# Attention and mixture-of-experts block on one core: routing placed in the score tail, expert tiles from the last value product on, shared chunks between them, roots in one operation

## The chip, the cores and the metric

The kernel runs on one core of a Trainium2 chip. The metric is device time in microseconds (us), the median of several executions. The engines are TensorE (PE: matmuls and transposes into eight PSUM banks), VectorE (DVE), ScalarE (ACT), GpSimd (POOL) and SyncE (SP: it only issues transfers here). Each works through its own instructions in order and waits on semaphores.

## The reference

```python
x = hidden                                   # 4 x 512 tokens of 256
q, k, v = x @ Wq.T, x @ Wk.T, x @ Wv.T       # rope on q and k, 16 heads of 16
attn = softmax(q k^T / 4) v                  # per head, 512 x 512 scores
mem_out = elu1(q) (elu1(k)^T v) / denom      # linear attention over the same v
x = layernorm(x + (g * mem_out + (1 - g) * attn) @ Wo.T)
cw = top-2 of softmax(x @ gate_weight.T)     # 8 experts, renormalised
y  = sum over the 2 experts e of cw_e * (silu(x wg_e^T) * (x wu_e^T)) wd_e^T   # width 176
y += (silu(x sg^T) * (x su^T)) sd^T          # shared expert, width 352
x = layernorm(x + y)
```

## The kernel before, in words

**Score loop.** Iteration `i`, unit `u` (16 units each) is a time slot; batch 3 is the last of four. Groups of four heads (16 groups `G`, four for each batch) pass twice: in slot (G, u) PE forms a 128x512 score block (L785) whose row maximum DVE takes (L1462); 32 units later (`LAG`) PE forms it again with the maximum subtracted (L803), ACT takes the exponential (L989) and, six units on, PE multiplies four blocks by the values (`value_product`, L769). So iterations 16 and 17 hold only the second pass: the *score tail*. The last value product is in slot (18, 2). The dictionaries `WEIGHTS`, `ROUTING` and `FINISH...` place every other step in a slot by hand, and every engine runs through the slots in the same order.

**Weights.** All feed-forward weights become pairs of half-precision parts: ACT or DVE writes the high part (`w_high`, L1047 on ACT, L1510 on DVE) and DVE the rest (`w_low`, L1516). They come through one raw buffer, so a load waits for the pieces of the one before it.

**First routing** (batches 0 to 2, `ROUTING`, slots (16, 0) to (17, 6)): softmax over experts, two choices, positions by a matmul (`pos`, L720), one-hot rows, and a list of tokens for each of 31 tiles by 24 matmuls (`idx`, L728). PE does `pos` and `idx` in its place in the slot order: the score matmuls behind them wait. Then POOL gathers token rows for the first six tiles (L1130).

**Shared expert.** Twelve *chunks* (batch, third of the width): `feature_chunk` runs twelve 512-column matmuls (L752: six for the gate, six for the up product), silu on ACT (L937), the product on DVE (L1309), its high part on ACT (L947) and the rest on POOL (L1119). Nine chunks are placed behind the last value product (`EARLY_AT`), the other three in steps -2 to 0 of the tile loop. Sixteen `down` pieces (nine matmuls, L830) add their result to `x_sb`.

**Finish of batch 3** (`FINISH_LAST`): transposes, output projection (L708), layer norm, router logits, between the nine chunks.

**Tile loop.** 46 tiles of 128 token rows, 31 of the first routing and 15 of the second. In step `k` PE does `t_gu` of tile k (L855), `t_ht` of k-1 (L868), `t_xt` of k+2 (L842) and `t_y` of k-2 (L880). Each lies in one PSUM bank and ends in ACT and DVE work: silu (ACT L966) and product (DVE L1545) before the next `t_gu`; high part (ACT L959, L973) and rest (DVE L1537, L1551) for the transposes; a copy (ACT L981) and a store by SP for `t_y`. The second routing runs inside steps -2 to 15.

**End.** `fetch` gathers a token's two expert rows (POOL, L1143), `combine` adds them (DVE L1559) and takes mean and variance (L1565, L1566), ACT takes the root (L1097), DVE scales the row (`norm`, L1573) and SP stores it. Twelve token tiles are combined from step 38 on, the last four after the last tile's store.

## Time and profile before

| | us |
|---|---|
| median of 3 runs | 537.63 (537.3 to 538.62) |
| the profiled execution | 536.66 |
| its span, first to last instruction | 534.8 |
| busy PE / DVE / ACT / POOL | 452.7 / 370.6 / 326.7 / 232.2 |

The span is 1.86 us shorter than the profiled execution's time. Busy time of PE is a sum over stages with different limits, and its matmuls take twice as long where the chip grants it 1.2 GHz in place of 2.4.

### The profile page before, as it was taken

What the parts mean: (1) busy time and instruction counts of PE and PEld (TensorE: products, weight loads), DVE (VectorE), ACT (ScalarE), POOL (GpSimd) and SP (SyncE); (2) the same over time, 40 slices, a digit from 0 to 9 for tenths busy, and PEclk for the clock granted to TensorE, in tenths of its full rate; (3) what the DMA queues carried; (4) which work ended last, traced back from release to release, by engine and by line L of the source; (5) the groups of instructions that cost most, each with busy time, mean ns of one, the idle gap of its engine ahead of it and who ended that gap; (6) DMA issues with size and microseconds to landing.
All of it is one profiled execution on the core that took longest, in us unless ns stands there. A gap on an engine that the chain in (4) does not pass through costs nothing.

```text
span 534.8 us, 8911 instructions
## 1 busy us (share of the span) xinstructions
PE 452.7 (85%) x2690; PEld 240.7 (45%) x2690; DVE 370.6 (69%) x855; ACT 326.7 (61%) x652; POOL 232.2 (43%) x248
## 2 busy tenths in 40 slices
PE   5479899999999999998989749987999999967630
PEld 2225344435444444453344113553788866644420
DVE  1878988777987689885988972445667544448656
ACT  0624797688986798865867436465434455557830
POOL 6128943574545663321222015354523244467413
PEclk9959999999999999997999769997999999996755
DMA  5999090703319015194030103410233344445423
GB/s 187 112 121 276 5 117 23 98 3 52 41 43 144 2 35 56 32 133 161 3 136 1 40 2 94 100 40 21 59 93 88 86 117 115 118 134 173 129 95 102
DMA packets 36480, 45.34 MB, mean 85 GB/s; under 512 B 6107, under 2 KB 32315, under 8 KB 36091
## 3 DMA queue, kind: packets, MB, share of 16 engines
q1 hardware_dynamic: 32691, 34.54, 31.7%
q0 software_dynamic: 3744, 10.23, 7.8%
q8 instruction: 24, 0.39, 0.3%
q14 instruction: 21, 0.17, 0.1%
HBM read 21.75 MB, written 10.22 MB: 60 GB/s over the span
## 4 chain that ended last, share of the span: by engine, by line
PE 59%; DVE 15%; ACT 6%; DMA 6%; POOL 5%; issue 5%; SPq 2%; ACTq 0%; POOLq 0%; DVEq 0%
PE bank L769 9%; PE bank L785 9%; PE bank L803 8%; PE bank L855 6%; PE bank L752 4%; PE bank L880 4%; PE bank L830 3%; PE bank L624 3%; DVE x_sb L1559 3%; DMA linear<-wguT 2%; SPq L545 2%; PE bank L619 2%; POOL work L1160 2%; PE bank L708 2%; DMA stack<-work 2%
## 5 line engine op out<-in xcount | busy, mean ns | idle before, releaser
L1462 DVE TENSOR_REDUCE mx<-bank 128x1 f32<-128x512 f32 x256 | 164.1, 683 | 33.5 <-PE bank L785 32.8
L989 ACT ACTIVATE probs_w<-bank 128x512 f32<-128x512 f32 x256 | 143.4, 599 | 57.5 <-PE bank L803 56.9
L785 PE MATMUL bank<-stack 96*128 96x512 bf16 x256 | 97.8, 396 | 12.1 <-DMA stack<-work 10.7
L803 PE MATMUL bank<-stack 99*128 99x512 bf16 x256 | 97.6, 395 | 5.5 <-ACT probs_w L989 4.8
L769 PE MATMUL bank<-probs_w,v_sb 128*32 128x512 f32 x512 | 71.0, 628 | 1.3 <-ACT probs_w L989 1.1
L855 PE MATMUL bank<-work,stack 128*128 x276 | 52.7, 328 | 16.2 <-DVE stack L1545 13.4
L785 PEld LDWEIGHTS bank<-stack 96*128 96x128 bf16 x256 | 25.6, 100 | 69.4 <-DVE mx L1462 37.4
L1545 DVE SCALAR_TENSOR_TENSOR stack<-bank,stack 128x176 f32<-128x176 f32 x46 | 15.7, 342 | 46.8 <-ACT stack L966 46.7
L803 PEld LDWEIGHTS bank<-stack 99*128 99x128 bf16 x256 | 25.0, 100 | 43.3 <-ACT probs_w L989 26.8
L880 PE MATMUL bank<-probs_w,stack 88*128 x276 | 41.6, 291 | 0.8 <-DVE stack L1551 0.8
L855 PEld LDWEIGHTS bank<-work,stack 128*128 128x128 f16 x276 | 25.8, 100 | 35.8 <-issue 24.7
L1143 POOL DMA_INDIRECT stack<-y_rows,slot_sb x32 | 30.8, 962 | 25.6 <-DMA y_rows<-stack 12.8
L752 PE MATMUL bank<-xT_sb,work 128*128 128x512 f16 (+1 forms) x144 | 35.1, 398 | 7.3 <-POOL xT_sb L1199 5.0
L966 ACT ACTIVATE stack<-bank 128x176 f32<-128x176 f32 x46 | 14.6, 316 | 41.6 <-PE bank L855 41.6
L1187 POOL CAST mpart<-mneg 16x128 bf16<-16x128 f32 x16 | 4.5, 280 | 80.8 <-DVE mneg L1266 80.8
L1160 POOL TENSOR_TENSOR work<-work,cs_sb 128x1024 f32<-128x1024 f32 x12 | 28.0, 2352 | 23.1 <-ACT work L927 23.1
L880 PEld LDWEIGHTS bank<-probs_w,stack 88*128 88x128 f16 x276 | 28.7, 104 | 5.7 <-issue 1.3
L1173 POOL TENSOR_TENSOR c_tok<-c_tok,mem_tok 128x256 f32<-128x256 f32 x16 | 12.4, 774 | 39.5 <-DVE c_tok L1275 39.5
L1309 DVE SCALAR_TENSOR_TENSOR v_sb<-bank,v_sb 128x512 f32<-128x512 f32 (+1 forms) x12 | 8.3, 690 | 29.8 <-PE bank L752 18.2
L752 PEld LDWEIGHTS bank<-xT_sb,work 128*128 128x128 f16 (+1 forms) x144 | 15.4, 110 | 24.6 <-issue 5.6
L1130 POOL DMA_INDIRECT pq_sb<-x_rows,idx_sb x16 | 15.3, 958 | 24.0 <-PE bank L842 23.3
L488 POOL TENSOR_TENSOR linear<-work 128x1024 f32<-128x1024 f32 (+1 forms) x8 | 15.8, 1970 | 20.0 <-ACT work L1063 14.6
(183 smaller groups left out, 830.8 us busy)
## 6 DMA issues: line engine op xcount, KB each, us to landing
stack<-work SPq DMA_DIRECT2D x96, 128.0 KB, 5.5
y_rows<-stack SPq DMA_DIRECT2D x46, 128.0 KB
linear<-wguT SPq DMA_DIRECT2D x2, 1760.0 KB, 9.1
xT_sb<-xT SPq DMA_DIRECT2D x4, 512.0 KB, 7.2
x_sb<-x SPq DMA_DIRECT2D x1, 2048.0 KB, 16.1
x_rows<-x_sb SPq DMA_DIRECT2D x4, 512.0 KB, 5.7
out<-x_sb SPq DMA_DIRECT2D x16, 128.0 KB, 1.7
linear<-wdT SPq DMA_DIRECT2D x1, 1408.0 KB
```

The source lines that it names most:

```text
L624: ins = nc.tensor.matmul(dst[:, 0:S], w[:, k, c * P:(c + 1) * P], xT_sb[:, b, k, :], start=(k == 0), stop=(k == HC - 1))
L752: ins = nc.tensor.matmul(dst[0:R, :], wpair[c][:, jw, first + f * P:first + f * P + R], xpair[b][:, jx, c, :], start=(c == 0 and p == 0), ...
L769: ins = nc.tensor.matmul(ps_o[32 * h:32 * h + 32, :], v_sb[:, b % 2, t, (G % GB) * HG + h, :], probs[:, (HG * m + h) % 8, :], start=(t == ...
L785: nc.tensor.matmul(banks[max_bank(n)][:, :], qk[0:KS, 0, i % RING, h, t * P:(t + 1) * P], qk[0:KS, 1, i % RING, h, :], start=True, stop=Tr ...
L803: nc.tensor.matmul(banks[bank][:, :], qk[0:KS + 3, 1, j % RING, h, t * P:(t + 1) * P], qk[0:KS + 3, 0, j % RING, h, :], start=True, stop=T ...
L830: ins = nc.tensor.matmul(ps_ys, hid[0:R, NS * b + f, jh, t * P:(t + 1) * P], wsd_sb[0:R, jw, f, :], start=(f == 0 and p == 0), stop=(f == ...
L855: ins = nc.tensor.matmul(ps_gu[:, 0:GU], xg[j % 2][:, jx, c, :], wpair[c][:, jw, bass.ds(expert[j] * GU, GU)], start=(c == 0 and p == 0), ...
L880: ins = nc.tensor.matmul(ps_y, ht[j % 2][0:FH, jh, k, :], wpair[3][0:FH, jw, bass.ds(expert[j] * (2 * H) + k * H, H)], start=(k == 0 and p ...
L989: nc.scalar.activation(probs[:, n % 8, :], banks[score_bank(n)][:, :], ACT.Exp, scale=SCALE)\
L1143: nc.gpsimd.indirect_dma_start(fetched[n % OUT_RING][k], None, y_rows[0:(FIRST_TILE[r] + TILE_BOUND[r]) * P, :], bass.IndirectOffsetOnAxis ...
L1160: ins = nc.gpsimd.tensor_tensor(prod[:, 2 * n:2 * n + 2, :], rot[w], cs_sb[:, n, :].unsqueeze(1).broadcast_to([P, HC, S]), ALU.mult)
L1462: nc.vector.tensor_reduce(mx[:, i % 2, h * TILES + t:h * TILES + t + 1], banks[max_bank(n)][:, :], AX_X, ALU.max)\
```

## The change

Weights are cut into seven loads in another order and all but the down weights (piece 6) are converted in iterations 13 to 15; every high part is now ACT's. The first routing stays in the score tail, its steps one to ten slots later, and its one-hot rows compare with a half-precision table. No chunk is placed before the tile loop: chunks (split into `shared_gate` and `shared_up`) stand in steps -2 to 4, 33, 35 and 37, the finish of batch 3 in steps -1 to 7, the second routing in 8 to 23. All PE work of these that goes through a generator bank uses bank 7 alone, and each opens only when the one before has been read. The tail's scores use three banks in place of five. The high part of the hidden chunk moves from ACT to POOL, just before the rest. The final roots of the first twelve token tiles are taken by one operation after the loop, those of the last four one by one; the scaling of odd tiles moves from DVE to ACT.

```diff
-WPIECES = (4, 4, 1, 4)
+WPIECES = (2, 1, 2, 2, 2, 2, 4)
+WRAW = (0, 4 * FS, 4 * FS + NS * H, 0, 4 * FS + NS * H, 0, 0)
...
 EARLY_AT = [
-    (18, 4), (18, 4), (18, 7), (18, 11), (18, 11), (19, 3), (19, 3), (19, 8), (19, 10),
 ]
...
-FINISH_LAST = {
-    "ct0": (0, 10), "ct1": (0, 12), "wo0": (0, 12), "wo1": (1, 1), "ln_sqrt": (1, 2), "ln_apply": (1, 2),
-    "xt0": (1, 4), "xt1": (1, 9), "logits": (1, 11), "x_high0": (2, 0), "x_high1": (2, 10),
+LAST_FINISH = {
+    1: ("ct0", "ct1"), 2: ("wo0", "wo1"), 3: ("ln_sqrt", "ln_apply"), 5: ("xt0", "xt1"), 6: ("x_high0", "x_high1"), 7: ("logits",),
 }
...
 WEIGHTS = {
-    ("w_high", 0): ((13, 6), (13, 10), (13, 12), (14, 5)), ("w_low", 0): ((13, 13), (14, 3), (14, 14), (14, 15)),
-    ("w_high", 1): ((15, 14), (16, 2), (16, 5), (16, 13)), ("w_low", 1): ((16, 6), (16, 12), (16, 12), (17, 9)),
-    ("w_high", 2): ((18, 2),), ("w_low", 2): ((18, 7),),
-    ("w_high", 3): ((19, 12), (20, 2), (20, 4), (20, 6)), ("w_low", 3): ((20, 0), (20, 4), (20, 6), (20, 8)),
+    ("w_high", 0): ((13, 2), (13, 3)), ("w_low", 0): ((13, 4), (13, 5)), ("w_high", 1): ((13, 5),), ("w_low", 1): ((13, 7),),
+    ("w_high", 2): ((13, 7), (13, 9)), ("w_low", 2): ((13, 9), (13, 11)),
+    ("w_high", 3): ((13, 14), (14, 0)), ("w_low", 3): ((14, 1), (14, 3)),
+    ("w_high", 4): ((14, 10), (14, 12)), ("w_low", 4): ((14, 12), (14, 14)),
+    ("w_high", 5): ((15, 0), (15, 2)), ("w_low", 5): ((15, 3), (15, 5)),
 }
...
 ROUTING = {
-    ("centre", 0): (16, 0), ("expert_exp", 0): (16, 2), ("weigh", 0): (16, 3), ("top0", 0): (16, 4), ("top1", 0): (16, 5),
-    ("shares", 0): (16, 6), ("pos", 0): (16, 8), ("bases", 0): (16, 9), ("experts", 0): (16, 10), ("picked", 0): (16, 11),
-    ("slots", 0): (16, 12), ("hi_hot", 0): (16, 14), ("lo_hot0", 0): (16, 15), ("lo_hot1", 0): (17, 1), ("lo_hot2", 0): (17, 3),
-    ("idx", 0): (17, 6),
+    ("centre", 0): (16, 1), ("expert_exp", 0): (16, 2), ("weigh", 0): (16, 3), ("top0", 0): (16, 4), ("top1", 0): (16, 6),
+    ("shares", 0): (16, 8), ("pos", 0): (16, 11), ("bases", 0): (16, 12), ("experts", 0): (16, 13), ("picked", 0): (16, 15),
+    ("slots", 0): (17, 1), ("hi_hot", 0): (17, 3), ("lo_hot0", 0): (17, 5), ("lo_hot1", 0): (17, 7), ("lo_hot2", 0): (17, 9),
+    ("idx", 0): (18, 0),
 }
 LAST_ROUTING = {
-    -2: ("centre",), -1: ("expert_exp", "weigh"), 1: ("top0",), 3: ("top1",), 5: ("shares",), 7: ("pos",), 8: ("bases",),
-    9: ("experts",), 10: ("picked",), 11: ("slots",), 12: ("hi_hot",), 13: ("lo_hot0",), 15: ("idx",),
+    8: ("centre",), 9: ("expert_exp",), 10: ("weigh",), 11: ("top0",), 12: ("top1",), 13: ("shares",), 15: ("pos",), 16: ("bases",),
+    17: ("experts",), 18: ("picked",), 19: ("slots",), 20: ("hi_hot",), 21: ("lo_hot0",), 23: ("idx",),
 }
-DOWN_AT = {b: range(1 + TILES * b, 1 + TILES * (b + 1)) for b in range(B)}
-LATE_CHUNKS_AT = (-2, -1, 0)
-FETCH_AT = [36, 36, 37, 37, 38, 39, 40, 41, 42, 43, 44, 45]
+DOWN_AT = {0: (3, 5, 7, 9), 1: (11, 13, 15, 17), 2: (31, 32, 34, 36), 3: (38, 39, 40, 41)}
+LATE_CHUNKS_AT = (-2, -2, -1, -1, 0, 1, 2, 3, 4, 33, 35, 37)
+FETCH_AT = range(34, 34 + NT - TILES)
+COMBINE_LAG = 3
 
 
 def after_loop():
 
-    order = []
+    order = [("w_high", (len(WPIECES) - 1, p)) for p in range(WPIECES[-1])]
     for k in range(-2, NR + 2):
+        order += [("w_low", (len(WPIECES) - 1, k + 2))] if k + 2 < WPIECES[-1] else []
         for kind, j in (("t_gu", k), ("t_ht", k - 1), ("t_xt", k + 2), ("t_y", k - 2)):
             if 0 <= j < NR:
                 order.append((kind, j))
         if XRING <= k + 2 + XRING < NR:
             order.append(("t_gather", k + 2 + XRING))
+        if k == -1:
+            order.append(("ot", NG - 1))
+        order += [(name, B - 1) for name in LAST_FINISH.get(k, ())]
         order += [(name, 1) for name in LAST_ROUTING.get(k, ())]
-        order += [("chunk", EARLY + n) for n, at in enumerate(LATE_CHUNKS_AT) if at == k]
+        order += [(part, EARLY + n) for n, at in enumerate(LATE_CHUNKS_AT) if at == k for part in ("shared_gate", "shared_up")]
         order += [("down", b * TILES + t) for b in range(B) for t, at in enumerate(DOWN_AT[b]) if at == k]
-        for lag, kind in ((0, "fetch"), (2, "combine"), (3, "norm")):
+        for lag, kind in ((0, "fetch"), (COMBINE_LAG, "combine")):
             order += [(kind, n) for n, at in enumerate(FETCH_AT) if at + lag == k]
-    late = [(kind, n) for lag, kind in ((0, "fetch"), (2, "combine"), (3, "norm")) for n, at in enumerate(FETCH_AT) if at + lag > NR + 1]
-    order += sorted(late, key=lambda s: s[1] + ("fetch", "combine", "norm").index(s[0]))
+    order += [("combine", n) for n, at in enumerate(FETCH_AT) if at + COMBINE_LAG > NR + 1]
     order += [("fetch", n) for n in range(NT - TILES, NT)]
+    order += [("late_sqrt", 0)] + [("norm", n) for n in range(NT - TILES)]
     for n in range(NT - TILES, NT):
-        order += [("combine", n), ("norm", n)]
+        order += [("combine", n), ("late_sqrt", n), ("norm", n)]
     return order
...
-    order = [max_bank(NG * UNITS - MAX_RING + k) for k in range(MAX_RING)] + [(tail + k) % SCORE_RING for k in range(SCORE_RING)]
-    return order[(n - tail) % 5]
+    return (4, 0, 1)[(n - tail) % 3]
...
-        ps_gate, ps_up, ps_gu = banks[0:3]
-        ps_ys, ps_y, ps_x, ps_h = (banks[n][:, 0:H] for n in (3, 4, 5, 6))
+        ps_gate, ps_up, ps_gu = banks[2], banks[3], banks[0]
+        ps_ys, ps_y, ps_x, ps_h = (banks[n][:, 0:H] for n in (1, 4, 5, 6))
...
-            return banks[7] if s in (("pos", 1), ("idx", 1)) else ps_gen[TURN[s] % 2]
+            return banks[7] if s in LATE_TURNS else ps_gen[TURN[s] % 2]
...
+                if i == NG - 3:
+                    sp.wait_ge(w_low, w_count(1))
+                    load_routed(3)
                 if i == NG - 2:
-                    sp.wait_ge(w_low, w_count(0))
-                    sp.dma_start(w_raw[:, 0:FALL], wguT[P:2 * P, :]).then_inc(ld_w[1], 16)
+                    for w in (4, 5):
+                        sp.wait_ge(w_low, w_count(w - 2))
+                        load_routed(w)
+                if i == NG - 1:
+                    sp.wait_ge(w_low, w_count(5))
+                    sp.dma_start(w_raw[0:FH, :], wdT).then_inc(ld_w[6], 16)
...
         def _(pe):
             def open_turn(s):
                 n = TURN[s]
-                if s in (("pos", 1), ("idx", 1)):
+                if s in LATE_TURNS:
                     after_turn(pe, TURNS[n - 1])
-                    after_turn(pe, TURNS[n - 2])
+                    if TURNS[n - 2] not in LATE_TURNS:
+                        after_turn(pe, TURNS[n - 2])
...
+            def shared_gate(n):
+
+                b, f = FEATURES[n]
                 if n == 0:
-                    pe.wait_ge(w_low, w_count(1))
+                    pe.wait_ge(w_low, w_count(0))
+                    pe.wait_ge(max_taken, NG * UNITS)
                 if f == 0:
                     pe.wait_ge(x_low, 2 * b + 2)
...
+                    pe.wait_ge(gate_taken if n <= EARLY else act_done, n)
+                shared_product(n, ps_gate, 0, gate_ready)
+
+            def shared_up(n):
+
+                if n >= 1:
+                    pe.wait_ge(up_taken, n)
+                shared_product(n, ps_up, FS, up_ready)
...
+            def shared_activation(n):
 
                 R = frows(FEATURES[n][1])
                 act.wait_ge(gate_ready, n + 1)
-                if n >= 2:
...
-                    act.wait_ge(score_ready, NG * UNITS)
-                act.wait_ge(up_taken, n + 1)
-                nc.scalar.activation(hid[0:R, n, 0, :], hfull[n % 2][0:R, :], ACT.Copy).then_inc(hid_high, 1)
+                    act.wait_ge(score_ready, (NG - 2) * UNITS)
+                else:
+                    act.wait_ge(up_taken, n)
+                if n < EARLY:
+                    nc.scalar.activation(gact[0:R, :], ps_gate[0:R, :], ACT.Tanh, scale=0.5 / WSCALE).then_inc(act_done, 1)
+                else:
+                    nc.scalar.activation(gact[0:R, :], ps_gate[0:R, :], ACT.Silu, scale=1.0 / WSCALE).then_inc(act_done, 1)
 
...
+                if name == "late_sqrt":
+                    act.wait_ge(stats_ready, NT - TILES if b == 0 else b + 1)
+                    t = slice(0, NT - TILES) if b == 0 else slice(b, b + 1)
+                    nc.scalar.activation(std[:, 0, t], mv[:, t, 1], ACT.Sqrt, bias=eps_sb[:, 0:1]).then_inc(std_ready, 1)
+                if name == "norm" and b % 2 == 1:
+                    act.wait_ge(shifts_ready, 1 if b < NT - TILES else b - (NT - TILES) + 2)
+                    row = x_sb[:, b, :]
+                    nc.scalar.activation(row, row, ACT.Identity, scale=std[:, 1, b:b + 1], bias=std[:, 2, b:b + 1])\
+                        .then_inc(normed[1], 1)
...
-            def rest(n):
+            def hidden_parts(n):
 
                 R = frows(FEATURES[n][1])
+                pool.wait_ge(up_taken, n + 1)
+                nc.gpsimd.tensor_copy(hid[n][0:R, 0, :], hfull[n % 2][0:R, :]).then_inc(hid_high, 1)
                 pool.wait_ge(hid_high, n + 1)
-                nc.gpsimd.tensor_tensor(hid[0:R, n, 1, :], hfull[n % 2][0:R, :], hid[0:R, n, 0, :],
-                                        ALU.subtract).then_inc(hid_low, 1)
+                nc.gpsimd.tensor_tensor(hid[n][0:R, 1, :], hfull[n % 2][0:R, :], hid[n][0:R, 0, :], ALU.subtract).then_inc(hid_low, 1)
...
-                    ins = nc.vector.tensor_scalar(lo_hot[24 * r + k], lanes, small(r, 0)[:, k:k + 1], None, ALU.is_equal)
+                    ins = nc.vector.tensor_scalar(lo_hot[24 * r + k], count_sb[:, 2, :], small(r, 0)[:, k:k + 1], None, ALU.is_equal)
...
+            def scales(n):
+
+                t = slice(0, NT - TILES) if n == 0 else slice(n, n + 1)
+                dve.wait_ge(std_ready, B + 1 if n == 0 else B + 2 + n - (NT - TILES))
+                link(nc.vector.reciprocal(std[:, 1, t], std[:, 0, t]))
+                nc.vector.scalar_tensor_tensor(out=std[:, 2, t], in0=mv[:, t, 0], scalar=-1.0, in1=std[:, 1, t],
+                                               op0=ALU.mult, op1=ALU.mult).then_inc(shifts_ready, 1)
+
+            def second_norm(n):
+
+                row = x_sb[:, n, :]
+                dve.wait_ge(shifts_ready, 1 if n < NT - TILES else n - (NT - TILES) + 2)
+                nc.vector.tensor_scalar(row, row, std[:, 1, n:n + 1], std[:, 2, n:n + 1], ALU.mult, ALU.add).then_inc(normed[0], 1)
```

## Rows read from the trace of the kernel before

**Rows 1.** Windows: bounds, length, busy PE, PEld, DVE, ACT, POOL, clock, DMA, GB/s.
```profile
238.60:291.50 52.90, 48.91 (x277) 21.29 (x276) 42.69 (x85) 36.57 (x64) 11.54 (x21) 0.94 0.27 84
291.50:325.40 33.90, 22.34 (x139) 6.46 (x138) 24.57 (x79) 16.93 (x34) 7.59 (x10) 0.75 0.13 39
325.40:377.60 52.20, 44.31 (x219) 24.89 (x218) 23.55 (x44) 28.40 (x45) 25.75 (x24) 0.93 0.21 53
377.60:425.40 47.80, 47.78 (x411) 39.62 (x409) 31.71 (x114) 20.22 (x66) 16.23 (x18) 1.00 0.33 87
425.40:475.50 50.10, 47.29 (x350) 33.72 (x349) 22.58 (x66) 27.80 (x88) 22.59 (x24) 1.00 0.44 117
475.50:514.90 39.40, 24.33 (x116) 15.24 (x114) 27.87 (x84) 29.52 (x54) 20.38 (x21) 0.71 0.45 134
514.90:534.80 19.90, 0.00 (x0) 0.00 (x0) 11.26 (x33) 1.95 (x7) 7.56 (x8) 0.50 0.34 105
```

**Rows 2.** Waits of PE from 238 to 380 (total, times, longest).
```profile
PE bank L728 <- DVE wk_sb L1428: 6.5, 1, 6.5
PE bank L752 <- POOL xT_sb L1199: 5.0, 1, 5.0
```

**Rows 3.** VectorE's timeline: first and last step of the first routing (start, length).
```profile
290.09 0.25 DVE L1319 TENSOR_REDUCE mem_tok<-lg_sb 128x12 f32<-128x96 f32 x1
...
316.71 0.19 DVE L1296 CAST idx_sb<-bank 128x31 uint32<-128x31 f32 x1 [0.98 <-PE bank L728]
```

**Rows 4.** VectorE's weight pieces on the tile work, 238 to 325 (ns).
```profile
L1516 DVE SCALAR_TENSOR_TENSOR work<-linear,work x8: 1064/1067/1228, 253.8 to 318.6; 128x880 f16<-128x880 f32 x8
L1510 DVE TENSOR_SCALAR work<-linear x4: 607/614/620, 287.7 to 308.3; 128x880 f16<-128x880 f32 x4
```

**Rows 5.** Chain of waits in the tile loop: a down piece, then two tiles' first products.
```profile
407.95 0.99 PE bank L830 x9
...
428.45 1.07 PE bank L855 x6
...
465.15 1.07 PE bank L855 x6
```

**Rows 6.** TensorE's timeline: 24 chunk matmuls, and 12 after a wait.
```profile
335.33 5.34 PE L752 MATMUL bank<-xT_sb,work 128*128 128x512 f16 x24
...
364.51 4.95 PE L752 MATMUL bank<-xT_sb,work 128*128 128x512 f16 x12 [5.01 <-POOL xT_sb L1199]
```

**Rows 7.** ScalarE's groups by form, 320 to 470: its last weight pieces.
```profile
L1047 ACT ACTIVATE probs_w<-linear 88x1024 f16<-88x1024 f32 x4 | 4.0, 1044 | 0.0
```

**Rows 8.** GpSimd's timeline: first gather, hidden part, a part beside VectorE's weight pieces.
```profile
320.45 1.14 POOL L1130 DMA_INDIRECT pq_sb<-x_rows,idx_sb  x1 [0.17 <-issue]
...
340.60 1.16 POOL L1119 TENSOR_TENSOR stack<-v_sb,stack 128x512 f16<-128x512 f32 x1 [1.44 <-ACT stack L947]
...
362.30 2.15 POOL L1199 TENSOR_TENSOR xT_sb<-xt,xT_sb 128x512 f16<-128x512 f32 x1 [2.21 <-ACT xT_sb L1034]
```

**Rows 9.** VectorE's timeline, 359 to 366: the weight pieces of that stretch.
```profile
359.38 6.16 DVE L1516 SCALAR_TENSOR_TENSOR probs_w<-linear,probs_w 88x1024 f16<-88x1024 f32 x4
```

**Rows 10.** Groups by form from 377 on: ScalarE's table loads.
```profile
L1097 ACT ACT_TABLE_LOAD x8 | 10.3, 1283 | 0.1
...
L966 ACT ACT_TABLE_LOAD x7 | 9.0, 1283 | 0.1
```

**Rows 11.** VectorE's timeline at the end: two combines in a row, the last four's ends.
```profile
475.77 1.01 DVE L1559 SCALAR_TENSOR_TENSOR x_sb<-stack,cw,x_sb 128x256 f32<-128x256 f32 x2 [1.07 <-DMA stack<-y_rows,slot_sb]
...
477.37 0.97 DVE L1559 SCALAR_TENSOR_TENSOR x_sb<-stack,cw,x_sb 128x256 f32<-128x256 f32 x2
...
522.22 1.01 DVE L1559 SCALAR_TENSOR_TENSOR x_sb<-stack,cw,x_sb 128x256 f32<-128x256 f32 x2 [4.34 <-DMA stack<-y_rows,slot_sb]
...
532.29 0.41 DVE L1573 TENSOR_SCALAR x_sb<-x_sb,mv,std 128x256 f32<-128x256 f32 x1
```

**Rows 12.** TensorE's timeline in the last tiles: a tile's first product after a wait.
```profile
481.61 1.94 PE L855 MATMUL bank<-work,stack 128*128 x6 [5.07 <-DVE stack L1545]
```

More of the change, by code:

```diff
@@ L217, in timetable @@
         for name, (i, u) in GROUP.items():
-            put(G + i, LAG + u, name, G)
-    for n, (i, u) in enumerate(EARLY_AT):
-        put(i, u, "chunk", n)
+            if (name, G) != ("ot", NG - 1):
+                put(G + i, LAG + u, name, G)
+    for n, places in enumerate(EARLY_AT):
+        for part, (i, u) in zip(("shared_gate", "shared_up"), places):
+            put(i, u, part, n)
     for j in range(XRING):
-        put(17, 10, "t_gather", j)
+        put(18, 1, "t_gather", j)
     return table
@@ L372, in build_block @@
         stats = sb("stats", [P, TILES, 6])
[L373 to L374 removed]
+        mv = sb("mv", [P, NT, 2])
+        std = sb("std", [P, 3, NT])
         gw_sb = sb("gw_sb", [P, HC, E])
[L377 to L380 removed]
+        route_sb = sb("route_sb", [P, NT + E * E + NT + TILE_BOUND[0] + E])
+        steps, before, token, tile_no, rank_sb = (
+            route_sb[:, sum(w[:n]):sum(w[:n + 1])] for w in [(NT, E * E, NT, TILE_BOUND[0], E)] for n in range(5))
+        count_sb = sb("count_sb", [P, 3, P], F16)
         cw = sb("cw", [P, 2, NT])
@@ L771, in value_product, with shared_down @@
                 ins.then_inc(pv_done, 1)
+            def shared_down(m):
+                b, t = m // TILES, m % TILES
+                if m == 0:
+                    pe.wait_ge(w_low, w_count(1))
+                if t == 0:
+                    pe.wait_ge(hid_low, NS * (b + 1))
+                if m >= 1:
+                    pe.wait_ge(y_taken, m)
+                for f in range(NS):
+                    R = frows(f)
+                    for p, (jh, jw) in enumerate(PASSES):
+                        ins = nc.tensor.matmul(ps_ys, hid[NS * b + f][0:R, jh, t * P:(t + 1) * P], wsd_sb[0:R, jw, f, :],
+                                               start=(f == 0 and p == 0), stop=(f == NS - 1 and p == 2))
+                ins.then_inc(y_ready, 1)
@@ new lines, in _, with stage @@
+            expert = {}
+            def stage(s):
+                name, n = s
+                if name in ROPED and n == 0:
+                    first_product(name)
+                elif banked_stage(s):
+                    banked(s)
+                if name == "shared_gate":
+                    shared_gate(n)
+                if name == "shared_up":
+                    shared_up(n)
+                if name == "down":
+                    shared_down(n)
+                if name == "t_xt":
+                    tile_transpose(n)
+                if name == "t_gu":
+                    tile_features(n)
+                if name == "t_ht":
+                    hidden_transpose(n)
+                if name == "t_y":
+                    tile_down(n)
@@ L902, in _ @@
+            for s in AFTER_LOOP:
+                stage(s)
         @block.scalar
@@ L1099, in _ @@
+            for s in AFTER_LOOP:
+                stage(s)
         @block.gpsimd
@@ L1214, in _ @@
+            for i, u in slots():
+                for s in stages(i, u):
+                    stage(s)
+            for s in AFTER_LOOP:
+                stage(s)
         @block.vector
@@ new lines, in _ @@
+            for i, u in slots():
+                if 0 <= i < NG:
+                    n = UNITS * i + u
+                    t, h = u // HG, u % HG
+                    dve.wait_ge(max_ready, n + 1)
+                    if u == 0 and i >= 2:
+                        dve.wait_ge(ready, TURN[("maxt", i - 2)] + 1)
+                    nc.vector.tensor_reduce(mx[:, i % 2, h * TILES + t:h * TILES + t + 1], banks[max_bank(n)][:, :], AX_X, ALU.max)\
+                        .then_inc(max_taken, 1)
+                for s in to_read(i, u, LATE_FOR_VECTOR):
+                    stage(s)
@@ L1596 @@
+            for s in AFTER_LOOP:
+                stage(s)
 def kernel(**inputs):
```

722 lines of the change are left out of this document (325 added, 397 removed).

## The prediction, made before the changed kernel was run

> **What bounds the kernel now.** I read the windows by stage first [rows 1], then the chain of waits and the timelines of PE, DVE, ACT and POOL inside the stages that looked loose. The windows are to be read as time against busy PE. From 238.6 to 291.5 (iterations 13 to 15) PE is busy 48.9 of 52.9 us. In the score tail, 291.5 to 325.4, it is busy 22.3 of 33.9, and part of that at half clock, since the stage's clock is 0.75. The stage of nine chunks, finish and first tiles takes 52.2 us at 44.3 busy; the two following are PE's own, 47.8 at 47.8 and 50.1 at 47.3. The last tiles take 39.4 at 24.3, with a clock of 0.71, and behind the last matmul lie 19.9 us without PE. So three stages hold the slack that an order of work can take away: 11.6 + 7.9 + 15.1 = 34.6 us.
>
> What ends the waits there is to be seen in three views. In the score tail PE stands 6.5 us before the index matmuls L728, for DVE's one-hot rows [rows 2]. Behind the last value product it stands 5.0 us for a POOL part [rows 2]. In the last tiles ACT loads a table for each root and one for the silu after it: 8 + 7 loads of 1.28 us [rows 10], and PE's next tile waits behind them [rows 12].
>
> **The change part by part.** The sum is made against the profiled execution, 536.66 us, which is its span of 534.8 and 1.86 around it; it lies 1.0 under the median of 537.63. V is the end of the last value product, 325.4 before.
>
> *Iterations 13 to 15.* DVE had four rests of 1.07 and one high part of 0.61 here [rows 4], 4.9 us. It gets all rests of the 7040 columns, 8 x 1.07 = 8.5, and the shared down weights, about 1: 4.6 us more; ACT gets about as much. DVE is busy 42.7 of 52.9 us [rows 1], so there is room, but the new pieces stand close together in slots (13, 2) to (13, 11), and PE waits when maxima are late. Bounds 0 (all in gaps) and +6 (none, and ACT late too). I take +3.3.
>
> *Score tail.* The first routing runs from 290.09 to 316.90 on DVE, 26.8 us [rows 3]. Six of the twelve weight pieces stand inside it, three of each kind: 3 x 0.61 + 3 x 1.07 = 5.0 us [rows 4], and these leave. So 21.8 are left; the half-precision table may save a little on 24 small operations, nothing is counted. It starts one slot later, 0.5. The index list is then there at 290.1 + 0.5 + 21.8 = 312.4. Before, twelve slots of score work still lay behind the list, 8.5 us to V. In the new order only one value product does, about 1 us: V = 313.4, 12.0 earlier. PE will idle before it, so I count 0.5 of it away: -11.5. Bounds: -3 (the list does not come sooner and only the order behind it gains), and -15.5 (no wait at all: PE's 22.3 busy us [rows 1], some 20 at full clock).
>
> *From V to the last matmul.* Before, 325.4 to 514.9, 189.5 us. A tile alone passes every 36.70 / 16 = 2.29 us, from first products of tiles 16 apart [rows 5]. A down piece is 0.99 [rows 5], and a tile with one takes 47.8 / 16 = 2.99 [rows 1], so under other PE work a tile costs 2.00. A chunk is half of 5.18 to 5.34, 2.6 [rows 6]. The finish of batch 3 is what remains of the busy 44.3 us [rows 1] after twelve chunks (31.2), 2.2 of half clock (4.95 against 2.75 in one chunk [rows 6]) and the first tile matmuls (about 3): 8, routing matmuls included. PE's work is then 23 tiles x 2.00 + 23 x 2.29 + 12 x 2.6 + 16 x 0.99 + 8 = 98.7 + 31.2 + 15.8 + 8 = 153.7.
>
> Waits on top: at the start 4.5. The first gather needs 1.14 to issue [rows 8] and some 3 to land (an estimate from the 7.3 us of store and fetch below), which costs 2 beyond the last value product; then ACT works through four weight pieces of 1.04 [rows 7] and a table load of 1.28 before the first silu, and the second gate product waits for it, 2.5. Behind such a pause of 5 us the next chunk ran at 1.2 GHz, 2.2 us dearer [rows 6], so +2.2. One generator bank in place of two: the second `ct`, `wo` and `xt` each wait until the first has been read, 1.2 + 2.2 + 1.0 = 4.4, estimated from the copies of 0.6 to 1.9 us behind each; bound below 0, where the reader comes at once. Two table loads around the second routing's exponential: 1.3 of their 2.6 come through. In steps 34 to 37 POOL has two fetches of 1.25, a gather and in every other step a hidden part, 6 us against PE's 4.8: the down piece behind the last chunk waits 2.8. At the end DVE sets the pace: a combine is 1.60, start to start [rows 11], and a tile's three DVE operations 0.95, 2.55 against 2.29, over six steps 2; the last two tiles have nothing beside them, 1.5. Together 18.7, so 172.4 and a gain of 17.1. The roots' part is inside it: no load stands in the loop, where 15 stood. Bounds: 158 (work and start alone) and 185 (all waits doubled).
>
> The Trainium skill (ScalarE: Activation LUTs, What ACT_TABLE_LOAD costs) has each switch of tables as the load of 1.28 us and a drain of 1.38. Here the trace differs: the groups of loads have 0.1 us of idle time in all [rows 10]. With that drain, 14 switches less would give 19 us more, and the sum would be 493.
>
> *After the last matmul.* The last four token tiles took 522.22 to 532.70, 2.6 each [rows 11]. Each gets one more small DVE operation (0.2), and two of the four lose a scaling (0.4) to ACT. Before them DVE has two combines, the factors of twelve tiles and six scalings, 2 x 1.6 + 0.5 + 6 x 0.4 = 6.1, under the 7.3 from the last matmul to the first combine, 514.9 to 522.2 [rows 1, 11], in which the last rows are stored and fetched. +0.7; bounds -0.5, and +10, if ACT's scaling needs a table of its own (eight loads).
>
> Sum: 536.7 + 3.3 - 11.5 - 17.1 + 0.7 = 512.1 us.
>
> **The rivals.** (a) *The routing keeps the score tail.* It was in the tail before; if DVE's steps also wait for ACT's exponential, for `pos` and for late maxima, V comes 8.5 us later: 520.5. For it speaks that PE waited there on DVE [rows 2]; against it that 5 us of pieces leave.
>
> (b) *POOL paces the chunks.* A hidden part is now two POOL operations where it was one of 1.16 [rows 8], and VectorE's last weight pieces run beside them. Where both ran before, POOL's part took 2.15 [rows 8] and DVE's pieces 6.16 / 4 = 1.54 [rows 9] where ACT's took 1.04 [rows 7]. At 2.15 a chunk costs POOL 4.3 and a gather 1.25, 5.55 a step against PE's 4.6; at two chunks in a step 9.9 against 7.2. Five such steps and two double ones, less what the ring of two hidden buffers hides, give +10, and another 2 at step 38: 524. The Trainium skill (SBUF — State Buffer, Who interferes with whom) says that a VectorE instruction with two SBUF inputs and a GpSimd instruction that reads SBUF exclude each other. The rows agree in kind, and by this rule POOL would be slow whenever the weight pieces run.
>
> (c) *All waits vanish.* POOL keeps up, the maxima hide the pieces: 498.
>
> (d) *Slower: the clock.* In the last tiles before, a wait of 1 to 5 us ahead of a tile's first product left TensorE at 1.2 GHz, 1.94 us in place of 1.07 [rows 12, 5], and the stage's clock at 0.71 [rows 1]. If the hand-overs between chunk, tile and POOL put such a wait into most steps of -2 to 17 and 31 to 47, each us of matmul costs another. It decides from 24.6 us of the 153.7 at the lower clock; with 40 the time is 552. Against it: tiles with down pieces ran at 1.00 throughout [rows 1].
>
> (e) *Nothing of it:* each gain is only moved, as when DVE bounds the whole loop. Then the time stays near 537; DVE's 22.6 of 50.1 us in the tile stage [rows 1] speaks against it.
>
> **How the numbers follow.** Chances: forecast 0.60 (503 to 519), (a) 0.12, (b) 0.14, (c) 0.08, (d) 0.04, (e) 0.02. Faster by over 0.3%, which is about what a measurement of this kernel tells from no change: 0.94; within it 0.02; slower 0.04. The predicted time is the forecast's, 512. The range takes in (a), (b) and the edge of (c): 499 to 528.
>
> **What the profile of the changed kernel would show.** Right: the wait before L728's successor falls under 2 us, and V lies near 317 on its clock; a chunk and a tile alternate with PE over nine tenths busy; between the first tile and the last no root's table load; the last matmul near 489. Wrong would be: iterations 13 to 15 longer than 59 us; PE waiting for `hid_low` or `up_taken`; a clock under 0.9 in the tile steps; loads of a table between the scalings.

## The result, and the profile after

The changed kernel took 517.81 us (median of four runs, 516.85 to 520.46) against 537.46 of the kernel before on the same chip: ratio 0.965, 95% interval 0.9598 to 0.9703. Run again later, it took 518.79 us, ratio 0.9684 (0.9652 to 0.9716). The prediction had 512.0, range 499 to 528. The profiled execution took 516.85 us, its span is 514.7, 20.1 shorter than before.

The windows by stage of the changed kernel, columns as in [rows 1]; the bounds are the same events, as far as they still exist:

```profile
238.90:301.10 62.20, 51.98 (x277) 22.15 (x276) 47.09 (x91) 40.28 (x72) 12.49 (x21) 0.89 0.36 100
301.10:325.40 24.30, 18.74 (x138) 5.47 (x136) 20.16 (x73) 16.55 (x32) 5.25 (x8) 0.96 0.07 23
325.40:371.50 46.10, 41.55 (x225) 25.21 (x226) 21.33 (x44) 21.17 (x41) 30.96 (x34) 0.95 0.19 58
371.50:440.00 68.50, 64.70 (x521) 50.31 (x520) 40.27 (x143) 36.33 (x112) 28.34 (x30) 1.00 0.37 98
440.00:493.40 53.40, 47.93 (x347) 35.09 (x345) 34.00 (x94) 20.50 (x63) 35.22 (x37) 0.97 0.44 117
493.40:514.70 21.30, 0.00 (x0) 0.00 (x0) 14.12 (x44) 7.39 (x15) 7.67 (x8) 0.52 0.50 162
```

Four stretches add up to the span, and the table below uses them for each run: A, from VectorE's maxima (`mneg`) of iteration 13 to those of the last; B, from there to V; C, from V to the end of the last matmul; D, the rest. A grew from 52.9 to 62.2, by 9.3. B shrank from 33.9 to 24.3, by 9.6. C went from 189.5 to 168.0, 21.5 less; D from 19.9 to 21.35, 1.45 more. With 0.3 of a later start that is -20.1. V lies at 325.4 in both kernels: what the tail gained, the iterations before it had lost.

**A.** ScalarE's timeline from 240 to 280, the changed kernel's first weight piece and its eighth, each with the idle time before it and what ended that:

```profile
244.21 0.79 ACT L1092 ACTIVATE work<-linear 128x704 f16<-128x704 f32 x1 [5.88 <-DMA linear<-wguT]
...
271.69 0.79 ACT L1092 ACTIVATE work<-linear 128x704 f16<-128x704 f32 x1 [3.23 <-DMA linear<-wguT]
```

TensorE's timeline of the same kernel shows what the exponentials queued behind these pieces cost:

```profile
246.03 0.61 PE L938 MATMUL bank<-stack 99*128 99x512 bf16 x1 [5.15 <-ACT probs_w L1136]
...
273.02 0.61 PE L938 MATMUL bank<-stack 99*128 99x512 bf16 x1 [2.56 <-ACT probs_w L1136]
```

SyncE's timeline there tells why the loads are late:

```profile
227.39 7.71 SPq L564 DMA_DIRECT2D stack<-work  x12
235.27 0.47 SPq L603 DMA_DIRECT2D linear<-wguT  x1
...
265.52 1.77 SPq L593 DMA_DIRECT2D stack<-mpart  x3
267.34 1.75 SPq L579 DMA_DIRECT2D linear<-wguT  x2
```

The first load is issued behind twelve stores (the stacked queries and keys) and lands after 8.92 us by the chain of waits. The eighth piece's load stands in SyncE's program behind iteration 14's stores of the maxima, though its buffer had been free since 257.8. A's clock fell from 0.94 to 0.89; of its 9.3 us, 3.1 are busier TensorE and 6.2 idle.

The kernel before already had one such wait, which stands in none of its rows above and in no term of the prediction. In its timelines of ScalarE and of TensorE the first weight piece waits 4.29 us for its load, and a score matmul 2.12 us for the exponentials behind it:

```profile
246.25 0.94 ACT L1047 ACTIVATE work<-linear 128x880 f16<-128x880 f32 x1 [4.29 <-DMA linear<-wguT]
```
```profile
247.73 0.61 PE L803 MATMUL bank<-stack 99*128 99x512 bf16 x1 [2.12 <-ACT probs_w L989]
```

**B.** VectorE's timeline of the first routing, answering to [rows 3], with three of its small steps:

```profile
299.66 0.25 DVE L1369 TENSOR_REDUCE mem_tok<-lg_sb 128x12 f32<-128x96 f32 x1
...
303.20 1.15 DVE L1389 TENSOR_TENSOR mem_tok<-mem_tok,route_sb 128x96 f32<-128x96 f32 x1
...
305.84 0.26 DVE L1389 TENSOR_TENSOR mem_tok<-mem_tok,route_sb 128x96 f32<-128x96 f32 x1
...
307.66 0.70 DVE L1403 TENSOR_TENSOR mem_tok<-mem_tok 128x12 f32<-128x12 f32 x1
...
323.54 0.19 DVE L1341 CAST idx_sb<-bank 128x31 uint32<-128x31 f32 x1 [0.94 <-PE bank L761]
```

The chain is 24.07 us long, where it was 26.81 and 21.8 had been expected. TensorE's timeline shows its wait ahead of the index matmuls, and the one value product that is left behind them:

```profile
322.75 0.35 PE L761 MATMUL bank<-feat_q,pq_sb 128*128 128x31 f16 x8 [2.54 <-DVE wk_sb L1478]
...
323.44 1.93 PE L812 MATMUL bank<-probs_w,v_sb 128*32 128x512 f32 x8
```

**C.** Waits of TensorE from 325.4 to 493.4 (total, times, longest), the largest; [rows 2] had 5.0 in one:

```profile
PE bank L855 <- DVE stack L1525: 2.7, 4, 1.2
PE bank L828 <- POOL stack L1166: 2.6, 1, 2.6
PE bank L741 <- DVE mv L1330: 1.9, 1, 1.9
PE bank L840 <- DMA pq_sb<-x_rows,idx_sb: 1.6, 1, 1.6
```

All its waits and issue pauses are 168.0 - 154.2 = 13.8 us. Three of them are for the generator's one bank; in TensorE's timeline:

```profile
346.80 0.66 PE L734 MATMUL bank<-ident_sb,c_tok 128*128 128x128 f32 x4 [0.69 <-ACT ct_sb L975]
...
355.62 1.99 PE L741 MATMUL bank<-wo_sb,ct_sb 128*128 128x256 f32 x8 [1.85 <-DVE mv L1330]
...
373.56 0.66 PE L748 MATMUL bank<-ident_sb,x_sb 128*128 128x128 f32 x4 [0.79 <-DVE xt L1335]
```

From 371.5 to 440 the clock is 1.00 and TensorE busy 64.70 of 68.50. Of the token tiles' root loads and the tiles' silu loads, which answer to [rows 10], one each is left in the changed kernel from 371.5 on:

```profile
L1009 ACT ACT_TABLE_LOAD x1 | 1.3, 1283 | 0.0
L1049 ACT ACT_TABLE_LOAD x1 | 1.3, 1283 | 0.0
```

**D.** VectorE's timeline, three of the last four combines, answering to the end of [rows 11]:

```profile
500.45 1.00 DVE L1539 SCALAR_TENSOR_TENSOR x_sb<-v_sb,cw,x_sb 128x256 f32<-128x256 f32 x2 [0.58 <-DMA v_sb<-y_rows,slot_sb]
...
503.93 1.00 DVE L1539 SCALAR_TENSOR_TENSOR x_sb<-v_sb,cw,x_sb 128x256 f32<-128x256 f32 x2 [0.63 <-DMA v_sb<-y_rows,slot_sb]
...
506.76 1.00 DVE L1539 SCALAR_TENSOR_TENSOR x_sb<-v_sb,cw,x_sb 128x256 f32<-128x256 f32 x2 [0.44 <-DMA v_sb<-y_rows,slot_sb]
```

They wait for fetched rows; the three waits make 1.65 us.

### The profile page after: what moved, and what is told of

The parts are those of the page before. It is cut to its first block, busy times and chain, and to the rows that moved or that the text cites. A ratio compares the mean times of both kernels' runs of the same rounds, so it can differ in the third digit from the quotient of the medians.

```text
span 514.7 us, 8881 instructions
## 1 busy us (share of the span) xinstructions
PE 442.4 (86%) x2690; PEld 237.6 (46%) x2690; DVE 363.4 (71%) x839; ACT 307.6 (60%) x629; POOL 240.4 (47%) x260
## 4 chain that ended last, share of the span: by engine, by line
PE 59%; DVE 14%; POOL 7%; DMA 6%; ACT 5%; issue 5%; SPq 3%; POOLq 0%; ACTq 0%; DVEq 0%
PE bank L812 8%; PE bank L920 8%; PE bank L855 7%; PE bank L938 7%; PE bank L777 5%; PE bank L880 5%; PE bank L828 3%; PE bank L657 3%; DMA linear<-wguT 3%; DVE mx L1635 2%; PE bank L741 2%; SPq L564 2%; PE bank L652 2%; POOL work L1209 2%; PE bank L840 2%
## 5 line engine op out<-in xcount | busy, mean ns | idle before, releaser
L855 PE MATMUL bank<-work,stack 128*128 x276 | 49.5, 316 | 4.5 <-DVE stack L1525 2.7
L938 PEld LDWEIGHTS bank<-stack 99*128 99x128 bf16 x256 | 24.9, 99 | 52.3 <-ACT probs_w L1136 40.4
L880 PE MATMUL bank<-probs_w,stack 88*128 x276 | 38.4, 276 | 0.9 <-DVE stack L1531 0.9
L1189 POOL DMA_INDIRECT v_sb<-y_rows,slot_sb x32 | 30.9, 967 | 13.9 <-issue 7.3
L880 PEld LDWEIGHTS bank<-probs_w,stack 88*128 88x128 f16 x276 | 27.0, 98 | 4.4 <-issue 1.2
L1024 ACT ACTIVATE stack<-bank 128x256 f32<-128x256 f32 x46 | 17.6, 383 | 11.9 <-PE bank L880 11.7
L1176 POOL DMA_INDIRECT pq_sb<-x_rows,idx_sb x16 | 15.5, 968 | 18.3 <-PE bank L840 12.0
L1359 DVE SCALAR_TENSOR_TENSOR stack<-bank,stack 128x512 f32<-128x512 f32 (+1 forms) x12 | 8.3, 690 | 21.5 <-ACT stack L988 16.3
## 6 DMA issues: line engine op xcount, KB each, us to landing
xT_sb<-xT SPq DMA_DIRECT2D x4, 512.0 KB, 7.7
x_rows<-x_sb SPq DMA_DIRECT2D x4, 512.0 KB, 5.4
```

The source lines that it names most:

```text
L855: ins = nc.tensor.matmul(ps_gu[:, 0:GU], xg[j % 2][:, jx, c, :], wr_sb[c][:, jw, bass.ds(expert[j] * GU, GU)], start=(c == 0 and p == 0), ...
L880: ins = nc.tensor.matmul(ps_y, ht[j % 2][0:FH, jh, k, :], wd_sb[0:FH, jw, bass.ds(expert[j] * (2 * H) + k * H, H)], start=(k == 0 and p == ...
L938: nc.tensor.matmul(banks[bank][:, :], qk[0:KS + 3, 1, j % RING, h, t * P:(t + 1) * P], qk[0:KS + 3, 0, j % RING, h, :], start=True, stop=T ...
L1024: nc.scalar.activation(y_sb[j % YRING], ps_y, ACT.Copy, scale=1.0 / WSCALE).then_inc(yt_taken, 1)
L1189: nc.gpsimd.indirect_dma_start(fetched[n % OUT_RING][k], None, y_rows[0:(FIRST_TILE[r] + TILE_BOUND[r]) * P, :], bass.IndirectOffsetOnAxis ...
```

## The experiments

Stretches in us, each from the run's one profile; medians and ratios over its timed runs, against the kernel before on the same chip (its medians beside them: 535.6 to 537.46).

| run | median | ratio (95%) | A | B | C | D |
|---|---|---|---|---|---|---|
| before | | 1 | 52.9 | 33.9 | 189.5 | 19.9 |
| changed | 517.81 | 0.965 (0.9598 to 0.9703) | 62.2 | 24.3 | 168.0 | 21.4 |
| changed, again | 518.79 | 0.9684 (0.9652 to 0.9716) | 64.1 | 23.6 | 170.1 | 21.1 |
| earlier load | 513.57 | 0.9554 (0.9528 to 0.958) | 56.9 | 24.4 | 169.9 | 21.1 |
| + later pieces | 507.59 | 0.944 (0.9405 to 0.9475) | 53.6 | 24.5 | 168.1 | 21.5 |
| last chunks earlier | 517.6 | 0.9624 (0.9588 to 0.9659) | 65.3 | 23.4 | 167.3 | 21.9 |
| a root per tile | 533.81 | 0.9934 (0.9904 to 0.9965) | 67.8 | 24.3 | 182.4 | 20.8 |
| old routing slots | 523.67 | 0.9779 (0.975 to 0.9808) | 65.4 | 29.6 | 166.7 | 21.2 |
| chunks bunched | 526.18 | 0.9819 (0.9784 to 0.9855) | 65.4 | 23.4 | 177.9 | 21.8 |
| stores held | 520.16 | 0.9715 (0.9687 to 0.9744) | 63.6 | 24.3 | 168.1 | 22.4 |
| finish in halves | 516.15 | 0.9634 (0.96 to 0.9669) | 62.3 | 24.3 | 162.8 | 21.1 |
| three joined | 501.12 | 0.9359 (0.9326 to 0.9392) | 52.3 | 23.4 | 160.7 | 21.4 |
| joined, stores held less | 502.4 | 0.9378 (0.9345 to 0.9411) | 52.4 | 23.4 | 160.7 | 22.5 |

A differs by up to 5.6 us between profiles whose program is the same there, 62.2 to 67.8. C differs by up to 3.4 us between the six profiles whose program is the same there, 166.7 to 170.1. So an edit of C is read from C and held against that range; a time alone can't show less than some 3 us of it.

**The changed kernel again.**

> The changed kernel itself, beside the joined versions. Theory (in these runs iterations 13 to 15 took 62.2 to 65.4 us with the same program, since the first weight load lands later or sooner behind the stores): 514 to 520 us.

It came so. In C it has the second `wo` product at half clock (1.2 GHz), 3.37 us for 1.99 in the first profile, and the gather 0.9 us later, and so 2.1 more.

**Iterations 13 to 15: loads or work.** First the load alone:

```diff
 if i == NG - 3:
-    sp.wait_ge(w_low, w_count(1))
-    load_routed(3)
+    for w in (3, 4):
+        sp.wait_ge(w_low, w_count(w - 2))
+        load_routed(w)
 if i == NG - 2:
-    for w in (4, 5):
-        sp.wait_ge(w_low, w_count(w - 2))
-        load_routed(w)
+    sp.wait_ge(w_low, w_count(3))
+    load_routed(5)
```

> One part of the loop is moved: SyncE issues the load of weight piece 4 in iteration 13, right behind that of piece 3, where the changed kernel issues it in iteration 14 behind the stores of that iteration's maxima. Theory (iterations 13 to 15 grew because ScalarE waits for loads of weights that land late): ScalarE's second wait for a weight load, 3.23 us at 271.69, goes; PE's idle of 2.56 us at 273.02 and the half clock behind it go with it; iterations 13 to 15 shorten by 3 to 5 us of their 62.2, and the time falls from 517.8 by as much. Rival (VectorE's added weight pieces make the maxima late, whenever the loads land): under 1 us, the wait of PE then stands before a maximum of VectorE.

A fell by 5.3 to 56.9, a little more than the theory had; the second wait is gone and the first, 5.5 us, stands. Then with the pieces later as well:

```diff
-    ("w_high", 0): ((13, 2), (13, 3)), ("w_low", 0): ((13, 4), (13, 5)), ...
+    ("w_high", 0): ((13, 9), (13, 10)), ("w_low", 0): ((13, 11), (13, 12)), ...
...
-    ("w_high", 5): ((15, 0), (15, 2)), ("w_low", 5): ((15, 3), (15, 5)),
+    ("w_high", 5): ((15, 3), (15, 5)), ("w_low", 5): ((15, 6), (15, 8)),
```

> As the run with the earlier load of piece 4, and the weight pieces of iterations 13 to 15 stand seven slots later, so that the first of them comes after the 8.92 us that its load took to land. Theory (late loads): both waits of ScalarE for a weight load (5.88 and 3.23 us) go, and PE's idle of 5.15 and 2.56 us behind them; iterations 13 to 15 shorten by 6 to 8 us of the 9.5 that they grew by, and the time is near 511. Rival (the work itself: 4.6 us more on VectorE and about as much on ScalarE): they still stand 7 to 9 us over the kernel before, the time stays within 2 us of 517.8.

A is 53.6, 0.7 over the kernel before, with the same work in it; the time fell by 10, a little past the 511. The window of A and the waits of TensorE in it, of this kernel:

```profile
240.20:293.80 53.60, 48.54 (x277) 20.68 (x276) 46.22 (x90) 40.36 (x72) 11.37 (x21) 0.97 0.43 117
```
```profile
PE bank L920 <- DVE mx L1635: 2.4, 4, 0.9
PE bank L938 <- ACT probs_w L1136: 2.2, 3, 1.5
```

VectorE and ScalarE have as many instructions as in the changed kernel, 90 and 72 against 91 and 72, and TensorE is 3.4 us less busy at a clock of 0.97 instead of 0.89. So the rival falls: of the 9.3 us, 8.6 were late loads and the clock behind them. The 0.7 that is left is not the price of the added pieces, since the kernel before has its own wait for a load in its 52.9 and this run has none; without that wait's 2.12 us of idle TensorE it would be near 51, and the pieces would cost up to some 3 us (an estimate from these rows; no run took that wait out of the kernel before).

**The routing's place in the tail.**

```diff
-    ("idx", 0): (18, 0),
+    ("idx", 0): (17, 6),
```

with all other routing slots, and the first gathers' (17, 10), as before (the slots that moved differ by one to ten, three are the same in both).

> One part of the change is undone: the slots of the first routing and of the first gather's issue are those of the kernel before; the weight pieces stay out of the tail and all else is as changed. Theory (the end of the score tail is set by how much score work is left behind the index list as well as by the length of VectorE's chain): the value products that now fill the chain stand behind it again, V comes 4 to 8 us later than 325.4, and the time is 522 to 526. Rival (the tail got shorter only because six weight pieces left VectorE): V and the time within 1 us.

B is 5.3 longer and the rival falls. The time is within the theory's numbers; V comes 8.7 us later, past its 8, but 3.2 of that are a longer A, which this edit does not touch. TensorE's timeline of the run, answering to the changed kernel's two rows above:

```profile
324.90 0.35 PE L761 MATMUL bank<-feat_q,pq_sb 128*128 128x31 f16 x8 [3.71 <-DVE wk_sb L1478]
...
332.99 1.06 PE L812 MATMUL bank<-probs_w,v_sb 128*32 128x512 f32 x8 [0.69 <-ACT probs_w L1136]
```

From the end of the list to V it takes 8.2 us, as before the change (8.5), where the changed kernel takes 1.7. VectorE's chain is 22.8 here, 1.3 shorter than in the changed kernel. So of the 9.6 us that B lost, 5.3 are the slots. The other 4.3 go with a chain that is 4.0 shorter than before; that they are the six pieces, 5.0 us of work, is argued, since no run put these back.

**The tile stretch: roots or interleaving.** Each tile gets its own root and scaling again:

```diff
-for lag, kind in ((0, "fetch"), (COMBINE_LAG, "combine")):
+for lag, kind in ((0, "fetch"), (COMBINE_LAG, "combine"), (COMBINE_LAG + 1, "late_sqrt"), (COMBINE_LAG + 1, "norm")):
...
```

> One part of the change is undone: each token tile has its own square root and scaling again, right behind its combine, as before the change. All else is kept. Theory (the table loads of the roots and the silu behind each stall the tile stages): 12 roots bring up to 24 loads of 1.28 us back into the tile loop; where chunks stand in the step they are partly hidden, in steps 18 to 47 without chunks a tile of 2.29 us waits for them. Expected 9 to 15 us more, 527 to 533, with the added time between V and the last matmul. Rival (the gain of this stretch came from interleaving the chunks alone): under 3 us more.

C is 14.4 longer, near the top of the theory's 9 to 15; the time rose by 16.0, with A 5.6 longer in the profile. Groups of the run with a root per tile, then its largest wait of TensorE from V on:

```profile
L1011 ACT ACT_TABLE_LOAD x8 | 10.3, 1283 | 0.1
L1051 ACT ACT_TABLE_LOAD x8 | 10.3, 1283 | 0.1
```
```profile
PE bank L857 <- DVE stack L1527: 8.9, 5, 3.2
```

Fourteen loads are back, not 24: the sixteen roots need eight. TensorE's waits grow by 9.2, its busy time by 5.2 (from 154.2 to 159.4): the clock in the stretch from 450 on falls to 0.86. The edit also brings back each tile's factors and scaling into the loop, and no run put back the loads alone. Then nine chunks at one step:

```diff
-LATE_CHUNKS_AT = (-2, -2, -1, -1, 0, 1, 2, 3, 4, 33, 35, 37)
+LATE_CHUNKS_AT = (-2, -2, -2, -2, -2, -2, -2, -2, -2, 33, 35, 37)
```

> One part of the change is undone: the nine chunks that the change spreads over steps -2 to 4 all stand in step -2 again, ahead of the first tiles; the last three stay at 33, 35, 37. Theory (the interleaving is worth little by itself, since PE's own work bounds this stretch; its worth is cover for the hand-overs of the finish and of the table loads): 1 to 4 us more than 517.8. Rival (interleaving is the main source of the 21.5 us gained between V and the last matmul): 8 us or more.

C is 9.9 longer, and here the theory fell: the rival's 8 or more came. TensorE's waits grow by 5.6, its busy time by 4.3, most of both between 357 and 383. Two rows of TensorE's timeline in that run:

```profile
362.27 1.07 PE L855 MATMUL bank<-work,stack 128*128 x6 [2.43 <-DVE stack L1525]
...
367.16 1.97 PE L855 MATMUL bank<-work,stack 128*128 x6
```

Without a chunk between them, the first tiles and the generator's hand-overs wait on ScalarE, VectorE and GpSimd in turn, and the products behind run at half clock, 1.97 us for 1.07. The interleaving's worth is this cover, and it is larger than I had it; but it is not the main source, since the roots with their scalings are worth more. The two edits sum to 24.3 us, more than the 21.5 that C gained: they may overlap, and C also pays for the one bank (next).

**One bank for the generator.**

```diff
-    1: ("ct0", "ct1"), 2: ("wo0", "wo1"), 3: ("ln_sqrt", "ln_apply"), 5: ("xt0", "xt1"), 6: ("x_high0", "x_high1"), 7: ("logits",),
+    1: ("ct0",), 2: ("ct1",), 3: ("wo0",), 4: ("wo1", "ln_sqrt", "ln_apply"), 6: ("xt0",), 7: ("xt1", "x_high0"), 8: ("x_high1", "logits"),
```

with the routing behind it from `centre` to `shares` one step later.

> Only the steps of the last batch's finish are changed: the two halves of each generator product stand in steps of their own, so that the second does not wait in the one bank for the reader of the first. Theory: the waits of PE of 0.69, 1.85 and 0.79 us for the one bank go, 3.3 us less. Rival (the matmuls between only shift the wait, or the later routing makes the second half of the tiles late): within 1 us of 517.8.

C is 162.8, 5.2 less and 3.9 under the lowest C with the old steps. The three waits for the one bank, 3.3 us, are gone; the other 1.8 are busy time, 152.4 against 154.2. The second `wo` product now follows other matmuls without a wait:

```profile
364.22 1.89 PE L741 MATMUL bank<-wo_sb,ct_sb 128*128 128x256 f32 x8
```

The time's interval overlaps the changed kernel's: the profile shows the gain, the time alone does not.

**The last chunks.**

```diff
-LATE_CHUNKS_AT = (-2, -2, -1, -1, 0, 1, 2, 3, 4, 33, 35, 37)
+LATE_CHUNKS_AT = (-2, -2, -1, -1, 0, 1, 2, 3, 4, 29, 31, 33)
```

> Only the steps of the last three shared chunks are changed: 29, 31, 33 in place of 33, 35, 37. Theory (two fetches, a gather and hidden parts of POOL crowd steps 34 to 38 and the pause ahead of a down piece drops the clock): PE's wait of 2.62 us for POOL's hidden part at 468.8 goes, and 1 to 2 us of tile matmuls at half clock behind it: 3 to 5 us less. Rival (the last tiles are paced by something else, the wait only moves to a later tile): within 1 us of 517.8.

The time did not move, as the rival had it. The profile says why. TensorE's timeline, changed kernel, the place itself:

```profile
468.81 1.16 PE L828 MATMUL bank<-cs_sb,stack 128*128 128x256 f16 x9 [2.62 <-POOL stack L1166]
469.80 1.62 PE L855 MATMUL bank<-work,stack 128*128 x6
```

This wait and the slow tile behind it are gone, and from the second tile's last products to the last matmul the run takes 128.1 us (366.83 to 494.95) where the changed kernel takes 132.0 (361.37 to 493.35): 3.9 less, the theory's size. Ahead of that point it took 3.1 more, for the same reasons as the changed kernel's second profile, a gather 1.0 us later and a `wo` product of 3.55 us, and A 3.1 more. The whole of C, 167.3, lies in the range of an unchanged one: as a time, and as a C, the gain stays unproven here.

**The last stores.** SyncE waits ahead of the first of its sixteen stores until fifteen token tiles are combined:

```diff
 n = j
+if n == 0:
+    sp.wait_ge(combined, NT - 1)
 sp.wait_ge(normed...
```

> The twelve finished token tiles are stored only after the last token tile has been combined but one, so that no store runs while the last rows are fetched. Theory (these stores delay the last fetches, and combines 13 and 14 wait 0.63 and 0.44 us for them): both waits go, the part behind the last matmul, 21.35 us, is about 1 us shorter, if the later stores do not end last. Rival (the fetches are late by their own queue): the waits stay; the time is the same or up to 2 us longer, because the stores come later.

Both have a part. DMA issues from 490 to 520, median from issue to landing in the last column, of the changed kernel and of this one:

```profile
v_sb<-y_rows,slot_sb POOLq DMA_INDIRECT x10, 3.4
```
```profile
v_sb<-y_rows,slot_sb POOLq DMA_INDIRECT x12, 2.7
```

The fetches land sooner (over ten fetches as in the first row the median is 2.7 us too), the last three combines no longer wait, and VectorE's last root factor starts 16.7 us behind the last matmul, where it was 18.2. But the sixteen stores then take to 518.0, 5.7 us after it, against 3.1, and D is 1.1 longer.

**Joined.** Later pieces with the earlier load, the earlier last chunks and the finish in halves; then with the stores held until thirteen tiles are combined.

> Three edits joined: weight pieces seven slots later with the earlier load, last chunks at 29, 31, 33, and the halves of the generator products in steps of their own. Theory (three separate waits, each with its own half clock): the stretches shorten one by one, iterations 13 to 15 near 54, from V to the last matmul near 159, in all 13 to 16 us under the changed kernel, 501 to 504. Rival (the chunks' gain and the finish's gain are one and the same cover, or the clock gives one back): 6 to 9 us under it.

> As the run with three edits joined, and the stores of the first twelve token tiles wait until thirteen tiles have been combined instead of fifteen. Theory (the stores slow the last fetches, while stores that all come last end the run): half of the 1.5 us that VectorE's end gained comes through, 0 to 1 us less than with three edits. Rival (the stores still end last): 0 to 1 us more.

The three gains join: A is 52.3 and C 160.7, 7.3 less than in the changed kernel, and 501.12 us is a version that beats both kernels, 6.4% under the one before and 16.7 us under the changed kernel, a little more than the 13 to 16. Holding the stores brings nothing: D is 22.5 against 21.4.

## Why the prediction was right, and where not

*Iterations 13 to 15, +3.3: mis-sized, +9.3, outside its bounds of 0 and +6.* The step priced the pieces' busy time and let the +6 stand for ScalarE being late. It did not ask when their data land. At (13, 2) a piece needs a load that SyncE issues at 235.27 behind twelve stores; a wait of ScalarE stops every exponential behind it, and TensorE then loses clock too. The two runs on loads show it: with the same work and no wait for a load, A is 0.7 us over the kernel before. The step had no term for a load's issue place and landing, though the kernel before had a wait of 4.29 us of this kind. The prediction's own sign of being wrong, iterations 13 to 15 longer than 59 us, came.

*Score tail, -11.5: -9.6.* The mechanism held, as the run with the old slots shows. The chain came out 2.3 longer than 21.8. A second normalisation of the context (`c_tok`, 0.6) now stands inside it; `L1389`, `L1403` and one step of the third one-hot tile took 0.9, 0.5 and 0.5 us longer than their like, each beside an operation of GpSimd (the last section shows two); the start waits 0.5 more for the maxima; the half-precision table gives 0.5 back, and a step that took 0.5 too long before no longer does. So TensorE's wait ahead of the index matmuls is 2.5, not under 2. V was expected near 317 and lies at 325.4: 6.0 of that are A, 1.9 the tail. The bound of -15.5 was no floor: it left 18.4 us, less than the 20 of TensorE's work that it named; that work took 18.7.

*V to the last matmul, -17.1: -21.5.* Of the 172.4 predicted, 4.4 were too many: the waits made 13.8 where 16.5 stood, TensorE's own work with its half clock 154.2 where 153.7 + 2.2 stood. The start cost 2.0 of waits where 4.5 stood, since the first silu had to wait 0.5 us only; the one bank took 3.3 for 4.4; the last hand-overs 2.8 for 3.5. The wait behind the last hidden part was 2.6 for 2.8. Waits without a term of their own made 3.0, where 1.3 stood for table loads. What the roots bring alone was no term of the sum; the run with a root per tile has it, with the scalings.

*After the last matmul, +0.7: +1.45.* Its named parts, four small operations of 0.2 and two scalings of 0.4 less, add up to nothing, so the +0.7 stood without a sum. The last four tiles took 12.1 us, from 500.45 to ScalarE's last scaling at 512.57, against 10.5; 1.07 of that are the two waits among them for fetches beside stores, which had no term. No table is loaded between scalings, as taken.

Of the rivals, (a) is contradicted: the tail did not keep its length, though V did not move. (b) had its place at one wait of 2.6 us, not at every chunk: the hidden part's cast took 0.61 and the rest 1.15, 1.8 together against 2.15 for each. Only the two casts that ran beside a weight piece of VectorE took 1.53 and 1.60, and no wait of TensorE followed from them. (c) and (e) did not come; (d) came in small, in A, and the stretches with tiles kept 0.95 to 1.00. The total fell 4.7 above the 512.1 of the sum, against the profiled 516.85: +6.0 in A, +1.9 in B, -4.4 in C, +0.8 in D, and 0.5 in the start and the time around the span. That the time lies so near the forecast is in part luck: of A's 6.0 too many C paid back 4.4, since its waits were priced too high.

## What to carry to other kernels

When work is moved earlier, move its loads in the queue too, and cost each moved piece by when its data land behind what that queue already carries: here a piece without data stopped ScalarE for 5.9 us, and nearly all of the 9.6 us that the tail gained was lost ahead of it. Look for such a wait in the kernel before, too: its 4.29 us of ScalarE stood in the trace. Work of TensorE that depends on nothing is cover for hand-overs: here nine chunks brought 9.9 us by their place alone. Read a change of a few us by stretches with fixed events at both ends, since another stretch may differ by more between two runs of the same program.
